# Moving a next image's raw loads, statistics and first shifted rows inside the layers before, in a four-layer convolution chain

### What does this kernel compute?

```python
def _gn(v, G=8, eps=1e-5):
    g = v.reshape(B_, G, C_ // G, H_, W_)
    m = jnp.mean(g, axis=(2, 3, 4), keepdims=True)
    s = jnp.var(g, axis=(2, 3, 4), keepdims=True)
    return ((g - m) / jnp.sqrt(s + eps)).reshape(v.shape)
# L0: pooled = x.mean((2, 3)); routing = softmax(pooled @ fc_w.T + fc_b)
#     kernels = einsum('bn,noihw->boihw', routing, w_experts); reflect padding, + bias
# L1, L2: circular 3x3 (fft with ortho norm); L3: kernel = filter_w[..., :, None] * eye(5), zero padding 2
x = x + _L0_conv_ref(_gn(x), w_experts, bias, fc_w, fc_b)
x = x + _L1_conv_ref(_gn(x), L1_weight)
x = x + _L2_conv_ref(_gn(x), L2_weight)
x = x + _L3_conv_ref(_gn(x), filter_w)
```

### Which lines change?

The image array grows from 22 to 25 slots and the separate stage buffers go; stages, ring and capture rows share slots 16 to 24 by tables. Raw units 0 to 4 live in slots 20 to 24 and are loaded and read for statistics while layer 2 (the second circular layer) runs; units 5, 6 and 7 are loaded there too, into slots that are overwritten again, for statistics alone, and are loaded a second time later. In the diagonal layer units 15 to 5 are loaded, and 15 to 8 are read. The head's four TensorE steps stand after halves 26, 27, 29 and 31 of the diagonal layer, and the first three shifted rows are issued after halves 25, 27 and 29, into slots 5, 4 and 3. In layer 0, units 0 to 3 need only the first five raw units padded, and the others all 16; the shifted rows of units 3 to 5 wait for the last stores out of slots 16 to 18.

```diff
-AHEAD = 5
-SHIFTED = 2
-SLOTS = 22
+SLOTS = 25
+RAW_SLOTS = (20, 21, 22, 23, 24, *range(6, UNITS), 19)
+FIRST_SLOTS = (5, 4, 3, *(16, 17, 18) * 4)
...
-RING_SLOTS = (17, 18, 16)
-CAPTURE_SLOTS = (21, 19, 21)
-STAGES = 3
+RING_SLOTS = (16, 17, 18)
+CAPTURE_SLOTS = (21, 22, 19)
+STAGE_SLOTS = (16, 17, 18)
+STAGES = len(STAGE_SLOTS)
+PEEKED = (5, 6, 7)
+PEEK_SLOTS = (20, 21, 23)
+PEEK_AT = (0, 1, 2)
+EARLY = (2, 4, 0, 1, 3)
+EARLY_AT = (3, 4, 6, 8, 10)
+MEAN_AFTER, VARIANCE_AFTER, LOGITS_AFTER, FLAT_AFTER = 26, 27, 29, 31
+ARRIVAL = (15, 14, 13, 12, 11, 10, 9, 8, 7, 6, 5)
...
-        stage = sb("stage", [P, STAGES, K, W])
...
+            return RAW_SLOTS[u] if layer == 0 else u
 
         def shifted(layer, u):
             if u == UNITS - 1:
                 return CAPTURE_SLOTS[layer]
-            return u + SHIFTED if layer == 0 else RING_SLOTS[u % RING]
+            return FIRST_SLOTS[u] if layer == 0 else RING_SLOTS[u % RING]
...
+        def padded_level(img, layer, units):
+            return img * UNITS + ((UNITS if units > len(EARLY) else len(EARLY)) if layer == 0 else units)
...
-                    level = sp.to_reg(capture_level(img, 0, 0))
-                    sp.wait_ge(filled, 1)
-                    sp.wait_ge(capture_lower, level)
-                    level = sp.to_reg(capture_level(img, 0, 1))
-                    sp.wait_ge(filled, 1)
-                    sp.wait_ge(capture_upper, level)
-                level = sp.to_reg(img * UNITS + (u + 2 if layer else UNITS))
+                if layer == 0 and RING <= u < RING + STAGES:
+                    with sp.If(img > 0):
+                        level = sp.to_reg(img * (out_uses(u % STAGES) * DMA))
+                        sp.wait_ge(filled, 1)
+                        sp.wait_ge(x_out[u % STAGES], level)
+                level = sp.to_reg(padded_level(img, layer, u + 2))
                 sp.wait_ge(filled, 1)
                 sp.wait_ge(padded[layer], level)
...
-            def first_rows(following):
-
-                for u in (2, 1, 0):
-                    level = sp.to_reg(following * (LAYERS * HALVES) - HALVES + (2 * ORDER.index(u + 1) + 2))
-                    sp.wait_ge(filled, 1)
-                    sp.wait_ge(conv_done, level)
-                    next_rows(following, 0, u)
-                capture(following, 0)
+            def first_rows(following, u):
+
+                level = sp.to_reg(following * (LAYERS * HALVES) - HALVES + (2 * ORDER.index(FIRST_SLOTS[u] - 1) + 2))
+                sp.wait_ge(filled, 1)
+                sp.wait_ge(conv_done, level)
+                next_rows(following, 0, u)
...
                         next_rows(img, layer, u)
-                        if layer > 0 and u == 0:
+                        if u == (0 if layer else RING + 1):
                             capture(img, layer)
                     end_rows(img, layer)
                 for turn in range(UNITS):
-                    if turn == UNITS - 1:
+                    if 12 <= turn < 12 + RING:
                         with sp.If(img < N_IMG - 1):
-                            first_rows(img + 1)
+                            first_rows(img + 1, turn - 12)
                     store(img, turn)
...
+            def peek_next(img, j):
+
+                following = nc.s_assert_within(img + 1, 1, N_IMG - 1, skip_runtime_bounds_check_because="only images before the last come here")
+                level = pool.to_reg(conv_level(img, 0, HALVES - 1))
+                pool.wait_ge(filled, 1)
+                pool.wait_ge(conv_done, level)
+                pool.dma_start(slot_run(PEEK_SLOTS[j]), dram_unit(x, following, PEEKED[j])).then_inc(peeked[j], DMA)
+
+            def load_over_peek(img, u, j):
+
+                level = pool.to_reg(raw_stats_level(img + 1, j + 1))
+                pool.wait_ge(filled, 1)
+                pool.wait_ge(raw_stats_done, level)
+                load_next(img, u)
+
...
-            for u in range(UNITS):
+            for u in (*EARLY, *ARRIVAL):
                 pool.dma_start(slot_run(native(0, u)), dram_unit(x, 0, u)).then_inc(raw_in[u], DMA)
-            for u in range(UNITS):
-                pool.wait_ge(raw_in[u], DMA)
-                reflect_unit(u)
+            for u in EARLY:
+                reflect_raw(0, u)
+            for u in range(RING):
+                next_rows(0, 0, u)
+            for u in ARRIVAL:
+                reflect_raw(0, u)
             pool.wait_ge(var_eps_done, 1)
             nc.gpsimd.tensor_tensor(root[:, :], var_eps[:, :], minus_half[:, :], ALU.pow).then_inc(root_done, 1)
-            for u in range(RING):
-                next_rows(0, 0, u)
...
+                        if layer == 0 and u == 1:
+                            capture(img, 0)
...
-                    with pool.If(img < N_IMG - 1):
-                        if layer == 0:
-                            load_after(img, 15, 0, HALVES - 1)
-                        if layer == 1:
-                            load_after(img, 14, 1, HALVES - 1)
+                        if layer == 2 and u in PEEK_AT:
+                            with pool.If(img < N_IMG - 1):
+                                peek_next(img, PEEK_AT.index(u))
+                        if layer == 2 and u in EARLY_AT:
+                            early = EARLY[EARLY_AT.index(u)]
+                            with pool.If(img < N_IMG - 1):
+                                if native(0, early) in PEEK_SLOTS:
+                                    load_over_peek(img, early, PEEK_SLOTS.index(native(0, early)))
+                                else:
+                                    load_after(img, early, 1, HALVES - 1)
+                        if layer == 2 and u - 4 in EARLY_AT:
+                            with pool.If(img < N_IMG - 1):
+                                reflect_raw(img + 1, EARLY[EARLY_AT.index(u - 4)])
                 inverse_root(layer_level(img, LAST))
                 level = pool.to_reg(img + 1)
                 pool.wait_ge(filled, 1)
                 pool.wait_ge(level_done, level)
                 for n, u in enumerate([UNITS - 1, 0, 1, *range(UNITS - 2, 1, -1)]):
                     level_unit(img, n, u)
+                    if n == 2:
+                        with pool.If(img < N_IMG - 1):
+                            load_after(img, ARRIVAL[0], LAST - 1, HALVES - 1)
                 with pool.If(img < N_IMG - 1):
-                    for u in (13, 12, 11):
-                        load_after(img, u, LAST - 1, HALVES - 1)
                     level = pool.to_reg(img + 1)
                     pool.wait_ge(filled, 1)
                     pool.wait_ge(edge_conv, level)
-                    for u in range(10, -1, -1):
-                        load_after(img, u, LAST, 2 * ORDER.index(u + AHEAD - 1) + 1)
-                        reflect_next(img, u + 5)
-                    for u in range(4, -1, -1):
-                        reflect_next(img, u)
+                    for i, u in enumerate(ARRIVAL[1:]):
+                        load_after(img, u, LAST, 2 * ORDER.index(native(0, u) - 1) + 1)
+                        if i >= 2:
+                            reflect_raw(img + 1, ARRIVAL[i - 2])
+                    first_rows(img + 1, 0)
+                    first_rows(img + 1, 1)
                 inverse_root(layer_level(img + 1, 0))
                 with pool.If(img < N_IMG - 1):
-                    first_rows(img + 1)
+                    first_rows(img + 1, 2)
+                    for u in ARRIVAL[-3:]:
+                        reflect_raw(img + 1, u)
 
         @block.scalar
         def _(act):
+            def stage_half(turn, first, n):
+                return stage_rows(turn)[:, first * W:(first + n) * W]
+
             def evict_half(img, layer, n):
 
                 level = act.to_reg(conv_level(img, layer, n))
                 turn, m = divmod(n, 2)
                 seam = list(SEAM_REPLACES).index((ORDER[turn], m)) + 1 if (ORDER[turn], m) in SEAM_REPLACES else None
                 if seam is not None:
...
-                level = act.to_reg(img + 2)
-                act.wait_ge(filled, 1)
-                act.wait_ge(top_done, level)
-                nc.scalar.activation(expd[:, :], logits[:, :], ACT.Exp, bias=top[:, 1:2], scale=1.0,
-                                     accum_out=total[:, 0:1]).then_inc(exp_done, 1)
+                    if n == LOGITS_AFTER + 1:
+                        level = act.to_reg(img + 2)
+                        act.wait_ge(filled, 1)
+                        act.wait_ge(top_done, level)
+                        nc.scalar.activation(expd[:, :], logits[:, :], ACT.Exp, bias=top[:, 1:2], scale=1.0,
+                                             accum_out=total[:, 0:1]).then_inc(exp_done, 1)
...
-            def raw_statistics(u):
+            def raw_statistics(u, slot):
 
                 for k in range(K):
-                    last = nc.vector.bn_stats(stats[:, u, k, :], image[:, native(0, u), k, PAD:PAD + W])
```

(141 more changed lines are left out.)

1 line of the change is left out of this document (removed).

### What did one profiled run look like?

The page is one execution under the profiler, slowest core; times in us unless marked ns, Lnnn a source line. Parts: engine busy times, 40 slices in busy tenths (PEclk is TensorE's granted clock), DMA queues, the critical chain, the costliest instruction groups (busy, mean ns, idle before and its releaser), DMA issues.

```text
span 3332.9 us, 123262 instructions
## 1 busy us (share of the span) xinstructions
PE 2807.2 (84%) x51470; PEld 1329.2 (40%) x51470; DVE 1463.7 (44%) x2600; ACT 1149.2 (34%) x1099; POOL 681.8 (20%) x2122
## 2 busy tenths in 40 slices
PE   2999859998699986999769997699976999769997
PEld 1355323463244532344323543245632445224453
DVE  6453444434444344443444434444343443444431
ACT  1333323333333333333333333333332333323334
POOL 2221212212122121221212212122121221212211
PEclk9999989998899988999989999899988999989998
DMA  8775587755877558775677756876577764776645
GB/s 296 197 200 153 212 278 196 199 156 214 272 196 194 160 227 263 197 193 150 257 244 195 188 146 275 241 196 181 136 292 227 194 184 133 306 219 185 170 123 204
DMA packets 115304, 687.57 MB, mean 206 GB/s; under 512 B 30976, under 2 KB 31616, under 8 KB 34048
## 3 DMA queue, kind: packets, MB, share of 16 engines
q0 software_dynamic: 56320, 339.54, 33.9%
q1 hardware_dynamic: 58368, 339.46, 33.2%
HBM read 137.01 MB, written 134.49 MB: 81 GB/s over the span
## 4 chain that ended last, share of the span: by engine, by line
PE 80%; DMA 7%; issue 6%; DVE 4%; POOL 1%; ACT 1%; DVEq 0%; POOLq 0%; ACTq 0%
PE psum L818 66%; PE psum L847 13%; DMA image<-x 5%; DMA image<-image 3%; DVE stats L613 1%; DVE early_agg L617 1%; ACT image L507 1%; PE psum L864 0%; DVE stats L602 0%; DVE agg L642 0%; PE psum L945 0%; POOL image L403 0%; POOL root L362 0%; POOL image L445 0%; DVE agg L617 0%
## 5 line engine op out<-in xcount | busy, mean ns | idle before, releaser
L818 PE MATMUL psum<-image,square_w 64*32 64x512 f32 x40960 | 2254.0, 598 | 124.0 <-issue 72.8
L818 PEld LDWEIGHTS psum<-image,square_w 64*32 64x32 f32 x40960 | 1097.0, 107 | 1245.9 <-issue 1223.3
L507 ACT ACTIVATE image<-psum,square_offset 128x1024 f32<-128x1024 f32 x768 | 856.1, 1116 | 1637.1 <-PE psum L818 1418.5
L612 DVE BATCH_NORM_STATS2 stats<-image 128x6 f32<-128x512 f32 x768 | 533.4, 695 | 1273.3 <-ACT image L507 1272.4
L847 PE MATMUL psum<-image,diagonal_w 64*32 64x512 f32 x8192 | 496.9, 627 | 106.2 <-issue 76.9
L613 DVE BATCH_NORM_STATS2 stats<-image 128x6 f32<-128x512 f32 x768 | 519.5, 676 | 0.0
L403 POOL DMA_DIRECT2D image<-image x360 | 177.0, 492 | 1533.2 <-PE psum L818 943.2
L602 DVE BATCH_NORM_STATS2 stats<-image 128x6 f32<-128x512 f32 x512 | 314.2, 679 | 297.3 <-DMA image<-x 283.5
L523 ACT ACTIVATE stage<-psum,offset 128x1024 f32<-128x1024 f32 x232 | 251.2, 1112 | 366.7 <-DMA out<-stage 150.8
L847 PEld LDWEIGHTS psum<-image,diagonal_w 64*32 64x32 f32 x8192 | 170.5, 111 | 406.7 <-issue 405.7
L405 POOL DMA_DIRECT2D image<-image x360 | 176.5, 490 | 5.3 <-issue 2.0
(11 more groups left out here) (79 smaller groups left out, 466.7 us busy)
## 6 DMA issues: line engine op xcount, KB each, us to landing
image<-image SPq DMA_DIRECT2D x752, 259.0 KB, 5.1
image<-image POOLq DMA_DIRECT2D x744, 259.0 KB, 5.2
image<-x POOLq DMA_DIRECT2D x128, 1036.0 KB, 14.5
out<-stage SPq DMA_DIRECT2D x128, 1024.0 KB, 12.2
image<-image SPq DMA_DIRECT2D x16, 194.2 KB, 3.7
image<-image POOLq DMA_DIRECT2D x16, 194.2 KB, 8.0
image<-image POOLq DMA_DIRECT2D x32, 64.8 KB, 7.3
image<-image SPq DMA_DIRECT2D x16, 64.8 KB, 3.3
```

What stands on the lines that cost most here:

```text
L507: nc.scalar.activation(image[:, u, 2 * m:2 * m + 2, at:at + W], psum[:, n % 4, :, :], ACT.Identity, bias=square_offset[:, :], scale=1.0).t ...
L612: nc.vector.bn_stats(stats[:, u, 2 * m, :], image[:, u, 2 * m, at:at + W])
L818: last = nc.tensor.matmul(psum[Q * cg:Q * cg + Q, n % 4, h, :], *p[t], start=(t == 0), stop=(t == taps(layer) - 1), tile_position=(SIDE * ...
```

### What were the times without the change?

| what | value |
|---|---|
| median of 3 runs | 3334.85 us (3330.86 to 3338.72) |
| profiled execution | 3334.63 us, span 3332.9 us |
| TensorE matmul busy | 2807.2 us (84%) |
| VectorE / ScalarE / GpSimd busy | 1463.7 (44%) / 1149.2 (34%) / 681.8 us (20%) |
| granted TensorE clock, mean | 0.934 of full speed |
| DMA | 687.57 MB, mean 206 GB/s |
| chain that ended last | PE 80%, DMA 7%, issue 6%, DVE 4% |

### What happened to the run time?

Change in run time: -0.3%.

The changed kernel takes 3323.4 us (median of 10 runs, 3310.36 to 3329.16) against 3332.18 us for the kernel before beside it: ratio 0.997, interval 0.9957 to 0.9982. It is faster by 0.3%; 3110 us had been forecast. The profiled executions have spans of 3320.6 and 3332.9 us.

A forecast was written before the change was run, and what follows sets the result against it. The prediction took the kernel to be bound by the hand-over between images, 42.8 us seven times. With 11 us remaining, 7 x 31.8 = 223 us plus about 2 us at start and end gave 3334.85 - 225 = 3110 us, range 3065 to 3170.

The forecast's parts named there:

- the gap is 42.8 us: Between images, from TensorE's end of the diagonal layer (430.85 us) to the next circular layer's long run (473.61 us); seven times, 299 us.
- Its three parts, 18.7, 10.5 and 11.6 us: Hand-over between images: waiting for the last raw load; statistics, moments and root; first shifted rows. All three move under matmuls.
- 11 us of it would remain: Hand-over, per image: 11 of 42.8 us stay on the path, so 7 x 31.8 = 223 us are saved.
- 4 us after the last half: End of the diagonal layer: about 4 us stay, since softmax, mixing and weights follow the logits placed after half 29.
- The forecast wait at unit 3 for its rows behind the last store: Next image's first layer: about 5 us, as unit 3's shifted rows go over a stage slot whose last store takes 12.4 us.
- The forecast wait for the raw mean inside the diagonal layer: Diagonal layer: about 2 us where the mean waits for unit 8, whose 13.1 us load starts nine halves earlier.
- layer 2 had room: Layer before the diagonal one: 8.3 MB more over some 80 us and 32 more statistics on VectorE should fit.
- start and end save 2 us: Start and end of the launch: about 2 us saved beside the 223 us of the hand-overs.
- The rival that DMA is saturated in the diagonal layer (3350 us): Diagonal layer: saturated DMA stalls TensorE at the head's waits, slots and padding restore the gap; some 3350 us, chance of slower 0.03.

### Why was the prediction wrong?

**What set the outcome.** The main cause is that the gap which the change closes was much smaller than was read (27.2 us and not 42.8) and shrank by 9 us only, and that the change moves loads instead of removing them, into stretches where they and the row copies fill the DMA engines. Over the launch the gap between images shrank by 63 us in the two traces. Layer 2 gave back 43 us, the start 10 us and layers 0 and 1 7 us; the diagonal layers won 7 us and the last image's end 3 us. That is 12 us in the profiled executions before rounding, 0.3% of the time. With the loads of layer 2 alone cut to a quarter the changed kernel took 3264.3 us, with those of the diagonal layer alone 3211.5 us, and the kernel before, with its own diagonal loads cut, 3192.8 us.

**That the gap is 42.8 us: wrong, and the largest miss.** The prediction took the distance from the chain's last diagonal piece (430.85 us) to the next image's first long run (473.61 us) as TensorE idle time. Its three parts, 18.7, 10.5 and 11.6 us, add up to 40.8 us. TensorE's own timeline has diagonal matmuls until 446.05 us: the gap is 27.6 us there and 27.2 us in the mean. The chain follows what ended last, and it left TensorE where the last load was issued, three turns before the layer's end. Of the 18.7 us counted as waiting for that load TensorE was idle in 4.2 us, from 446.05 to 450.29 us; its statistics, moments and root took 10.5 us more, and rows and start 12.8 us. The 15.6 us between 42.8 and the mean of 27.2 us, seven times, are 109 us of forecast gain that did not exist. The Trainium skill, Perfetto Trace Analysis, section Optimization Strategy, advises to find the gaps between slices on the engine that is optimized; this trace shows why, 27.6 against 42.8 us.

**That 11 us of it would remain: mis-sized, 18.3 us.** This is another 51 us. The 11 us were 4 us after the last half, 2 us inside the diagonal layer and 5 us at unit 3 of layer 0; the 18.3 us all stand in the place of the 4. Two things make them up that the prediction had not counted, or not enough:

- ScalarE's exponential stood behind half 30 of the 32, which waits for the store out of its stage slot. That store took 15.87 us to land, and the same store in the kernel before 12.89 us. With the exponential issued behind half 29 the mean gap was 11.2 us and the kernel took 3294.9 us.
- Between the head's last matmul and the first one of layer 0 TensorE has 7.5 us with no releaser, 7.8 us in the mean over the images. With TensorE's loop written out it is 0.38 us, the gap 10.3 us and the time 3278.0 us: it is the cost of the loop's branch back, a term that the prediction put at nothing. In the kernel before the same place showed 8.85 us, 10.2 us in the mean, while the first shifted rows were landing too. So taking the rows out of it, for which the prediction counted 11.6 us, won 2.4 us. That the branch stood under the rows there is likely, as the same instruction packet moves 3.1 to 4.2 us before layer 0, but the kernel before was not run without its loop.

The forecast wait at unit 3 for its rows behind the last store is there, but small: layer 0 grew by 0.5 us, not 5. The forecast wait for the raw mean inside the diagonal layer did not come up either: at none of the seven hand-overs did TensorE idle ahead of the matmul for it.

**That layer 2 had room: wrong, 43 us.** The prediction compared GB/s: 139 in layer 2 against 311 in the diagonal layer. The share of time the DMA engines were busy stood in the same row, 0.52, against 0.78. Layer 2's copies within SBUF fill the engines at fewer GB/s than loads do. The start of the changed kernel shows both at a share of 9 tenths or more (slices of 1.55 us; loads alone, then loads beside row copies, then loads again):

```profile
DMA  0199999999999999999999999999999999999999
GB/s 0 20 248 417 404 430 430 409 422 436 406 440 403 425 394 341 283 262 257 267 257 246 273 289 289 385 422 422 422 428 417 406 428 428 428 428 299 214 214 209
```

Some 400 to 440 GB/s are had with loads, 246 to 289 beside row copies. In layer 2 the share rose from 0.49 to 0.69, in bursts to full, and the shifted rows issued in such a burst landed in 8.6 to 13.5 us instead of 2.9 to 5.3; TensorE stood there for 4.3 us in the second image. With these eight loads (8.5 MB an image, not 8.3) cut to a quarter, and every wait and instruction kept, layer 2 went from 126.1 to 119.4 us and those pauses were gone.

**That start and end save 2 us: wrong.** The last image's end won 3 us, but the start lost 10 us: the first shifted rows of the first image now go among its raw loads, whose last one lands at 59.1 us instead of 48.1. With the rows put back behind the loads layer 0 starts at 63.1 us, and the kernel took 3309.6 us.

**The rival that DMA is saturated in the diagonal layer (3350 us): right that it is, too dear in size.** With full loads the stretch from the last moments to the end of the diagonal layer takes 84.0 us before and 83.1 us after. With loads cut to a quarter it takes 69.6 and 71.3 us, as in the last images, which load nothing (69.3 and 71.0 us). So some 14 us an image are the loads' traffic in the kernel before, and 12 us in the changed one. The stalls that the rival forecast at the head's steps in this layer did not come: TensorE's pauses around them, 0.8 to 1.8 us, are near the 1.2 to 2.1 us that it has between halves in the kernel before. Three fewer loads of 1.06 MB in this stretch are worth 7.5 us at 422 GB/s, an estimate from the full slices; stretch and gap together fell by 9.9 us, from 111.3 to 101.3. With the loads cut to a quarter in both kernels they are 90.0 and 85.1 us: out of the traffic's way, the new order of the head is worth 4.9 us an image. How the 9.9 us divide between the three loads and the new order was not run by itself.

**Left open.** Why TensorE's branch costs as much as 7.8 us is not settled: with the diagonal loads cut to a quarter it is still 6.8 us in the mean, so their traffic makes little of it. The Trainium skill, Runtime: NRT & Kernel Launch, section Instruction fetch mechanics, says that a taken branch to a target outside the sequencer's present window has to fetch its page by DMA first. By that rule the written-out loop has no such stall, and the run agrees (0.38 us). The trace agrees too: 16 KB on an instruction queue start 3.1 to 3.5 us before the first matmul of layer 0 at every hand-over, and are absent from there with the loop written out. What fills the 3.6 to 6.8 us between the head's last matmul and that packet stays open. A kernel with several of these mends together was not run.

### What carries over to other kernels?

Measure the idle time of the limiting engine on its own timeline before you price a hand-over: a chain of waits may leave the engine long before the engine stops. Judge room for more transfers by the DMA engines' busy share, and by what kind of transfer fills it, not by GB/s; where they are full, moving a load earlier moves its cost. When a covered wait is removed, ask what stood under it: here a loop's branch (7.8 us) and an exponential queued behind a store (7.1 us) made up most of the 18.3 us that were left.

### What did the runs show of the hardware that was not expected?

- The loop's branch on TensorE cost about 7 us an image (7.8 us in the mean with it, 0.4 us without), and still 6.8 us with a quarter of the diagonal loads' bytes. 16 KB on an instruction queue moved 3.1 to 3.5 us before the engine went on.
- The 16 DMA engines were full at about 425 GB/s with loads of 1.06 MB, and at 246 to 289 GB/s with copies within SBUF of 259 KB beside them.
- A store of 1 MB landed in 11.9 us by the median over the launch, and in 15.9 to 17.1 us (the thirteenth store of an image, seven images) where the first shifted rows were issued around it; the same store took 12.7 to 13.8 us in the kernel before.
